# Inverse softmax sums of the first attention through 8-column sums, unit matrices and matmuls of ones, and matmuls of ones in the first laps of a four-block attention kernel

**Profiler page.** The page is one execution under the profiler, slowest core; times in us unless marked ns, Lnnn a source line. Parts: engine busy times, 40 slices in busy tenths (PEclk is TensorE's granted clock), DMA queues, the critical chain, the costliest instruction groups (busy, mean ns, idle before and its releaser), DMA issues.

```text
span 1838.0 us, 20837 instructions
## 1 busy us (share of the span) xinstructions
PE 1558.0 (85%) x6468; PEld 690.1 (38%) x6468; DVE 1125.7 (61%) x1912; ACT 816.3 (44%) x1514; POOL 274.4 (15%) x305
## 2 busy tenths in 40 slices
PE   6579769998889889899889898899889888986992
PEld 3236325433343335333353334333343335322430
DVE  5454564766568584877558574777567573766601
ACT  1113301465327552465327552466326562763770
POOL 5003012110130103110130102200140104010000
PEclk6779957998889899898889898998888899987995
DMA  2000022012120303011120303002020303022101
GB/s 51 12 12 7 6 35 47 12 20 50 22 45 7 81 1 64 8 29 53 19 49 7 81 1 59 14 18 64 12 54 7 69 3 64 7 69 43 29 12 36
DMA packets 31569, 58.64 MB, mean 32 GB/s; under 512 B 14678, under 2 KB 16862, under 8 KB 31456
## 3 DMA queue, kind: packets, MB, share of 16 engines
q1 hardware_dynamic: 27296, 50.41, 12.8%
q0 software_dynamic: 4160, 6.83, 2.5%
HBM read 14.37 MB, written 4.50 MB: 10 GB/s over the span
## 4 chain that ended last, share of the span: by engine, by line
PE 64%; DVE 15%; issue 9%; ACT 4%; DMA 3%; SPq 3%; POOL 2%; DVEq 0%; ACTq 0%; POOLq 0%
PE ps L1337 64%; DVE mx L1283 5%; DVE x L1189 3%; ACT p L1015 2%; DVE x L1232 1%; SPq L689 1%; DMA invw<-inverse_sums 1%; DMA qp<-q3h 1%; POOL kp L838 1%; DVE mx L1279 1%; DVE x L1237 1%; DVE x L1196 1%; DVE hn L1226 1%; DVE x L1195 1%; SPq L666 1%
## 5 line engine op out<-in xcount | busy, mean ns | idle before, releaser
L1283 DVE TENSOR_REDUCE mx<-ps 128x1 f32<-128x512 f32 x1024 | 647.9, 683 | 267.5 <-PE ps L1337 265.6
L1015 ACT ACTIVATE p<-ps 128x512 f32<-128x512 f32 x1024 | 551.4, 599 | 313.7 <-PE ps L1337 312.6
L1337 PE MATMUL ps<-kp,qp 63*128 63x512 f32 x1024 | 417.1, 508 | 69.7 <-DVE mx L1283 34.1
L1337 PE MATMUL ps<-qp,kp 64*128 64x512 f32 x1024 | 382.1, 468 | 17.1 <-ACT p L1015 12.4
L1337 PEld LDWEIGHTS ps<-qp,kp 64*128 64x128 f32 x1024 | 165.6, 192 | 359.0 <-ACT p L1015 283.4
L1337 PE MATMUL ps<-p,vt 128*32 128x512 f32 x2048 | 295.6, 633 | 3.8 <-ACT p L1015 2.4
L1337 PEld LDWEIGHTS ps<-kp,qp 63*128 63x128 f32 x1024 | 176.1, 203 | 192.6 <-DVE mx L1283 124.0
L980 ACT ACTIVATE p<-ps 128x512 f32<-128x512 f32 x128 | 76.3, 597 | 255.8 <-PE ps L1337 231.1
L1337 PE MATMUL ps<-p,vT 128*128 128x512 f32 x256 | 143.5, 662 | 2.5 <-ACT p L980 2.4
L849 POOL TENSOR_TENSOR acc<-acc,p 128x512 f32<-128x512 f32 x96 | 126.2, 1315 | 63.4 <-ACT p L980 60.3
L1279 DVE TENSOR_REDUCE mx<-ps 128x1 f32<-128x512 f32 x128 | 82.1, 682 | 37.2 <-PE ps L1337 37.2
(11 more groups left out here) (192 smaller groups left out, 1663.5 us busy)
## 6 DMA issues: line engine op xcount, KB each, us to landing
qp<-q3h SPq DMA_DIRECT2D x128, 64.0 KB, 2.9
xin<-in_x SPq DMA_DIRECT2D x8, 512.0 KB, 4.6
acc<-inverse_sums SPq DMA_DIRECT2D x16, 256.0 KB, 3.4
kp<-k3h POOLq DMA_DIRECT2D x64, 64.0 KB, 4.1
qp<-q3l SPq DMA_DIRECT2D x64, 64.0 KB, 3.2
x3a<-x SPq DMA_DIRECT2D x8, 512.0 KB, 4.6
kp<-k3h SPq DMA_DIRECT2D x64, 64.0 KB, 2.5
x3b<-x3a SPq DMA_DIRECT2D x8, 512.0 KB, 2.9
```

Source lines behind the costliest of these rows:

```text
L1015: a.activation(p3[:, s % 2, i, :], ps[:, SB + (u + 1) % 3, :], ACT.Exp).then_inc(sem("p3_ready"), 1)
L1283: v.tensor_reduce(mx3[:, i, c, h:h + 1], ps[:, bank, :], AX.X, ALU.max).then_inc(sem("mx3_ready"), 1)
L1337: return nc.tensor.matmul(o, l, r, start=start, stop=stop)
```

**Timings so far.**

| what | before |
|---|---|
| median of 3 runs | 1834.67 us (1830.48 to 1840.71) |
| the profiled execution: its time, its span | 1839.56 us, 1838.0 us |
| TensorE (PE) busy | 1558.0 us (85%) |
| VectorE (DVE) busy | 1125.7 us (61%) |
| ScalarE (ACT) busy | 816.3 us (44%) |
| mean granted TensorE clock | 0.874 |
| chain that ended last, by engine | PE 64%, DVE 15%, issue 9% |
| reciprocals of `x` (L1189): number, mean, share of that chain | 16, 3.36 us, 3% |
| the 18 matmuls of ones ahead of the first load | 7.00 us |
| one theta-phi product of 128 x 512 at granted clock 0.50, and at 1.00 | 2.07 us, 1.02 us |

**Reference program.**

```python
theta_x = conv1x1(w_theta, b_theta).reshape(b, CI, h * w)
phi_x = _maxpool2(conv1x1(w_phi, b_phi)).reshape(b, CI, -1)
g_x = _maxpool2(conv1x1(w_g, b_g)).reshape(b, CI, -1)
f = jnp.einsum('bcn,bcm->bnm', theta_x, phi_x)
f_div_C = jax.nn.softmax(f, axis=-1)
y = jnp.einsum('bnm,bcm->bcn', f_div_C, g_x).reshape(b, CI, h, w)
...
return W_y + x
```

**Change tried.** The 8 blocks of 128 queries are now summed with `x1` on the left and 64 columns of ones on the right, which puts each query on a partition; VectorE inverts 8 columns in one instruction, and multiplies the unit matrix by them into `x1` in two instructions of 128 x 512. A matmul with ones on the left spreads each half again over all partitions, and ScalarE copies it from PSUM into `x1`. The steps of the task are renumbered. In the first window, laps 0 to 17 have four matmuls of ones each, where laps 9 and 10 had one. Two semaphores for memory that is set once became one.

```diff
-    "fill": "000000000110000000...",
+    "fill": "444444444444444444...",
...
-            "L0.0": {..., 23: 15, 25: 15, 27: 15, 29: 15, 31: 16, 33: 17},
+            "L0.0": {..., 23: 15, 25: 15, 27: 15, 29: 15, 31: 15, 33: 16, 35: 17},
...
-            "L0": {..., 25: 146, 27: 152, 29: 155, 31: 156, 33: 161},
+            "L0": {..., 25: 146, 27: 152, 29: 155, 31: 155, 33: 156, 35: 161},
...
+        inv0 = sb("inv0", [128, NC])
...
# ScalarE
+                for h in range(NH):
+                    yield at(bt, "L0", 30 + 2 * h)
+                    wait(act, sem("inv0_ps"), bt, NH + 1, h + 2)
+                    a.copy(half(x1, h), ps[:, bank_of(bt), :]).then_inc(sem("inv0_ready"), 1)
...
# VectorE
-                for h in range(NH):
-                    yield at(bt, "L0", 28 + 2 * h)
-                    wait(dve, sem("den0_ps"), bt, NH, h + 1)
-                    v.reciprocal(half(x1, h), ps[:, bank_of(bt), :]).then_inc(sem("inv0_ready"), 1)
+                yield at(bt, "L0", 28)
+                wait(dve, sem("inv0_ps"), bt, NH + 1, 1)
+                link(v.reciprocal(inv0[:], ps[:, bank_of(bt), 0::CI]))
+                for h in range(NH):
+                    v.tensor_tensor(half(x1, h).rearrange("p (c q) -> p c q", q=128), ident[:].unsqueeze(1).to_broadcast([128, NC // 2, 128]),
+                                    inv0[:, NC // 2 * h:NC // 2 * (h + 1)].unsqueeze(2).to_broadcast([128, NC // 2, 128]), ALU.mult).then_inc(sem("diag0_ready"), 1)
...
# TensorE
+                yield at(bt, "L0", 27)
+                wait(pe, sem("p0_added"), bt)
+                for c in range(NC):
+                    last = mm(ps[:, bank_of(bt), CI * c:CI * (c + 1)], part(x1, c), ones[:, 0:CI])
+                last.then_inc(sem("inv0_ps"), 1)
                 for h in range(NH):
-                    yield at(bt, "L0", 27 + 2 * h)
+                    yield at(bt, "L0", 29 + 2 * h)
+                    wait(pe, sem("diag0_ready"), bt, NH, h + 1)
                     if h:
                         wait(pe, sem("inv0_ready"), bt, NH, h)
-                    else:
-                        wait(pe, sem("p0_added"), bt)
-                    mm(ps[:, bank_of(bt), :], ones[:], half(x1, h)).then_inc(sem("den0_ps"), 1)
+                    mm(ps[:, bank_of(bt), :], ones[:], half(x1, h)).then_inc(sem("inv0_ps"), 1)
```

More of the change, by code:

```diff
@@ L706, in passes @@
                             if mb.is_number(0):
-                                sp.wait_ge(sem("k_ones"), 3)
+                                sp.wait_ge(sem("heads_set"), 5)
                             sp.dma_start(raw(nmrow[0:1, :]).rearrange("p (a b) -> p a b", b=128), raw(nm2T[:])).then_inc(sem("nm2_row_in"), 16)
@@ L834, in pack @@
                     if bt.is_number(0):
-                        pool_e.wait_ge(sem("k_ones"), 3)
+                        pool_e.wait_ge(sem("heads_set"), 5)
                     carry_wait(bt, g)
@@ L1106, in late_start @@
                 for t in vt3:
[L1107 to L1110, removed]
+                    v.memset(t[:], 1.0).then_inc(sem("heads_set"), 1)
+                v.memset(raw(qp[:]), 0.0).then_inc(sem("heads_set"), 1)
+                v.memset(raw(nmrow[:]), 0.0).then_inc(sem("heads_set"), 1)
+                v.memset(raw(kp[:]), 1.0).then_inc(sem("heads_set"), 1)
             def linker(stage, bt, per):
@@ L1167, in non_local @@
             def non_local(bt):
-                link = linker("l0", bt, 2)
+                link = linker("l0", bt, 3)
                 for h in range(NH):
@@ L1185, in non_local @@
                                     ALU.max, negate=True).then_inc(sem("nm0_ready"), 1)
+                yield at(bt, "L0", 28)
+                wait(dve, sem("inv0_ps"), bt, NH + 1, 1)
+                link(v.reciprocal(inv0[:], ps[:, bank_of(bt), 0::CI]))
                 for h in range(NH):
-                    yield at(bt, "L0", 28 + 2 * h)
-                    wait(dve, sem("den0_ps"), bt, NH, h + 1)
-                    v.reciprocal(half(x1, h), ps[:, bank_of(bt), :]).then_inc(sem("inv0_ready"), 1)
+                    v.tensor_tensor(half(x1, h).rearrange("p (c q) -> p c q", q=128), ident[:].unsqueeze(1).to_broadcast([128, NC // 2, 128]),
+                                    inv0[:, NC // 2 * h:NC // 2 * (h + 1)].unsqueeze(2).to_broadcast([128, NC // 2, 128]), ALU.mult).then_inc(sem("diag0_ready"), 1)
                 for h in range(NH):
-                    yield at(bt, "L0", 32 + 2 * h)
+                    yield at(bt, "L0", 34 + 2 * h)
                     wait(dve, sem("y0_ps"), bt, NH, h + 1)
@@ L1442, in non_local @@
                     mm(ps[:, bank_of(bt), :], part(ph, k // NH), half(th, k % NH)).then_inc(sem("s0_ps"), 1)
+                yield at(bt, "L0", 27)
[3 more added lines that the diff above has]
+                last.then_inc(sem("inv0_ps"), 1)
                 for h in range(NH):
-                    yield at(bt, "L0", 27 + 2 * h)
+                    yield at(bt, "L0", 29 + 2 * h)
+                    wait(pe, sem("diag0_ready"), bt, NH, h + 1)
                     if h:
                         wait(pe, sem("inv0_ready"), bt, NH, h)
-                    else:
-                        wait(pe, sem("p0_added"), bt)
-                    mm(ps[:, bank_of(bt), :], ones[:], half(x1, h)).then_inc(sem("den0_ps"), 1)
+                    mm(ps[:, bank_of(bt), :], ones[:], half(x1, h)).then_inc(sem("inv0_ps"), 1)
                 for h in range(NH):
-                    yield at(bt, "L0", 31 + 2 * h)
+                    yield at(bt, "L0", 33 + 2 * h)
                     if h:
@@ L1610, in passes @@
                 if bt.is_number(0):
-                    pe.wait_ge(sem("v_ones"), 2)
+                    pe.wait_ge(sem("heads_set"), 5)
                     pe.wait_ge(sem("wo_in"), 16)
-                    pe.wait_ge(sem("k_ones"), 3)
+                    pe.wait_ge(sem("heads_set"), 5)
                 heads, attention = bt.exists(), (bt + 1).exists()
```

**Outcome.** New time over old: 0.9863, so faster.

| what | before | after |
|---|---|---|
| median | 1835.62 us (1830.48 to 1840.71, 4 runs) | 1813.34 us (1801.2 to 1818.76, 4 runs) |
| ratio to before, 95% interval | | 0.9863 (0.9828 to 0.9898) |
| span of the profiled execution | 1838.0 us | 1810.6 us |
| PE busy | 1558.0 us | 1568.9 us |
| DVE busy | 1125.7 us | 1089.3 us |

What follows compares the result with a forecast made beforehand. TensorE was taken to bound the kernel, standing behind VectorE's reciprocals where the change acts. Five windows 20 us, images 1 and 2 8, start 4 and 4 sum to 36 us, a few given back: 1802 us, range 1785 to 1822.

Steps and rivals of the forecast that it cites:

- That TensorE stood behind the reciprocals of 3.36 us: Steady window: TensorE waits 2.56 and 2.73 us for VectorE's reciprocals, then clock 0.54 over ten microseconds; all such waits 39.0 us.
- The added work: New inverse: eight sums about 2.1 us, unit matrices about 1.5 us of VectorE, two ScalarE copies about 0.7 us each.
- 4 us for each of five windows, 20 us: Steady windows: first sum to end of first product with the values falls from 13.6 to about 9.5 us.
- The part forecast at 9.5 us: Steady window, first sum to end of first product with the values: 13.6 us before, about 9.5 forecast.
- the allowance of 1 us for other work: Last item in the 9.5 us, beside sums 2.1, reciprocal and first unit matrix 1.1, spreads with copies 3.6, product 1.8.
- Images 1 and 2 give about 4 us each, 8 us: First window: images 1 and 2 were each to save about 4 us, 8 us together.
- The start, through matmuls of ones in the first laps: Image 0: clock held from 20 us on; about 4 us kept up to the reciprocal, 4 more in its chain.
- The way to a slower time: Fillers fail to hold the clock, costing 15 us; extra ScalarE round eats the steady gain: 1847 us; slower 0.04.

**Why the prediction was right in the direction and the main term, and where it was not.**

The main cause of the measured gain is the new inverse in the five steady windows. Applied to images 3 to 7 alone, with the start and the first three images as before, it gave 1813.7 us against 1837.3, as much as the whole change (1813.3 against 1835.6, ratio 0.9863). In four of those windows the stretch from GpSimd's addition to the copy of the negated maxima fell from about 17.8 to 12.5 us, in the fifth to 15.1. The gain lies in the part from the first sum to the transpose of the maxima, which fell by 5.2 us, from 13.7 to 8.5, and two things make it up. With the old reciprocals kept and only TensorE's clock held up by matmuls of ones in the waits for them, that part went to 11.4 us: the clock is 2.3 us. The other 2.9 us are the shorter chain: two reciprocals of 3.36 us each became one of 0.21, a unit matrix of 0.69 and two copies of 0.58 us each, and the eight small sums of 2.00 us come on top of two products of 128 x 512 as before; by these durations 2.7 us, measured 2.9.

Point by point:

- That TensorE stood behind the reciprocals of 3.36 us, and ran at half clock behind the waits for them: right in the five steady windows. In the first window it was not always so; there image 1, with the same reciprocals and matmuls of ones in the first laps, ran its 18.5 us at a granted clock of 1.00. TensorE's wait for the reciprocals' line, 39.0 us in all, became 8.2 us for the copies by ScalarE and 1.5 us for the unit matrices, in the waits of TensorE after:

```profile
PE ps L1344 <- ACT x L905: 8.2, 13, 2.3
...
PE ps L1344 <- DVE x L1195: 1.5, 2, 1.0
```

- The added work was sized right at full clock: eight sums forecast at 2.1 us took 2.00, unit matrices forecast at 1.5 us took 1.29, copies forecast at 0.7 us took 0.58.
- "4 us for each of five windows, 20 us": right and a little small. It was 5.2 to 5.4 us in four and 2.6 in one, where the clock fell all the same; 23.8 us. The part forecast at 9.5 us took 8.5; the allowance of 1 us for other work was not needed.
- "Images 1 and 2 give about 4 us each, 8 us": wrong, and this is the term that failed. It is zero. From GpSimd's addition to its last instruction on VectorE image 1 took 18.5 us with the old inverse and 18.4 with the new at full clock, and 23.5 and 23.7 at a lower one; image 2, again at equal clocks, took 24.9 and 25.1, and 27.5 and 27.8. The 4 us were carried over from the steady window without a look at what runs beside. In the first window TensorE has work of the second attention (the projections of its values) beside the first reciprocal, and the table leaves the first spreading matmul behind it; only the second reciprocal made TensorE wait, 2.76 us in image 1, and the longer small sums and the second spread with its copies take that up.
- The start, through matmuls of ones in the first laps: 8 us were forecast, 4 up to the reciprocal and 4 in the rest of image 0's chain. In the profile of the whole change it was 4.3 and 2.2, 6.5 us together (image 0's last instruction began at 61.1 us, not 67.5 us); with the matmuls of ones alone it was 4.8 us. They held the clock at 1.00 from 20 to 33 us, where it was 0.50, and the reciprocal couldn't begin before VectorE's memsets ended at 46.4 us, as forecast; but the eight small sums, at half clock, ended at the same moment. By image 3's addition nothing of the 6.5 us was left in that profile, where 15 us more at half clock came between. The times show 3 to 4 us for the matmuls of ones alone (1833.5 against 1837.3), with an interval that includes none, and nothing for them on top of the new inverse (1813.3 with, 1812.2 without).
- The way to a slower time, that the matmuls of ones don't hold the clock and cost 1.7 us a lap, did not occur: the score products at the start, with four matmuls of ones between them, began 1.9 us apart where it was 2.86.
- The terms came to 36 us, of which 33 were forecast, and 22 were measured between the medians (interval 19 to 32 us). The sum was too large by the 8 us of images 1 and 2 and by a start that the times hardly show. With the measured sizes the five windows give 23.8 us and the start 3 to 6; this fits the interval. That the profiled span fell by 27.4 us, about the same, is in part luck: outside of the five stretches it lost the start's gain and 5.7 us more and won 9.0 us back at the end, with the granted clock. That the time of 1813 us lies in the range of 1785 to 1822, in spite of a missing term of 8 us, owes something to the range's width. Whether the changed order also moves the falls of the clock was not settled.

**What to carry to other kernels.**

A value that is the same in all partitions need not be computed in all of them: turn it so that it lies across the partitions, do the costly elementwise operation on a few columns, and let TensorE spread the result, where TensorE would only have waited. Price such a wait with what it does to TensorE's clock afterwards, and count the saving of each place by what runs beside the wait there: the same edit gave 5.3 us in windows where TensorE had nothing else placed in the waits, and nothing where another task's work stood in one of them and the next step behind it. Where the clock falls by itself in other stretches, compare stretches of equal granted clock, or times of many runs; one profile's total is off by several microseconds either way.

**What the runs showed of the hardware.**

- The cost of a reciprocal goes with the columns: 3.36 us for 128 x 512 out of PSUM (6.6 ns a column), 0.21 us for 128 x 8, and in other steps of the kernel 0.18 us for 128 x 4 and 0.55 us for 128 x 64. All have 128 partitions, so these rows don't show whether the partitions count. A product of 128 x 512 with two broadcast operands took 0.69 us, a fifth as long as the reciprocal.
- Eight float32 sums with 64 columns of ones on the right take 2.00 us at full clock and 3.67 us at half, both set by their sixteen weight loads:

```profile
884.27 1.86 PEld L1344 LDWEIGHTS ps<-ones,x 128*128 128x128 f32 x16 [0.24 <-issue]
```
```profile
42.67 3.48 PEld L1344 LDWEIGHTS ps<-ones,x 128*128 128x128 f32 x16 [3.94 <-POOL x L800]
```

  That is 0.116 us a load at full clock and 0.218 at half. The Trainium skill, in "TensorE: Matmul & The Clock Gate", section "LDWEIGHTS (loading the stationary operand)", counts a load by its columns, divided by 1.2 and in nanoseconds; by that 128 columns take an estimated 107 ns. The trace agrees within a tenth at full clock; at half clock a load took twice that. Since the loads take 1.86 of the 2.00 us, fewer columns on the right should save little; no run tried it.
- Short waits don't make the clock sure. Three kernels ran the same new inverse in five steady windows each; in each of their profiles the clock fell to half for 6.8 us in one of the five (image 4's twice, image 5's once) and stayed at 1.00 in the other four, where TensorE's waits were as short.
